# Carrying the residual in PSUM from one transformer layer to the next

**Profiler page.** The page is one execution under the profiler, slowest core; times in us unless marked ns, Lnnn a source line. Parts: engine busy times, 40 slices in busy tenths (PEclk is TensorE's granted clock), DMA queues, the critical chain, the costliest instruction groups (busy, mean ns, idle before and its releaser), DMA issues.

```text
span 596.8 us, 9856 instructions; the slowest of 8 cores (593.6 to 596.8 us)
## 1 busy us (share of the span) xinstructions
PE 555.9 (93%) x3144; PEld 364.1 (61%) x3144; DVE 492.9 (83%) x874; ACT 425.8 (71%) x1033; POOL 360.0 (60%) x324
## 2 busy tenths in 40 slices
PE   8999999998899988999999998979989979799988
PEld 4878878533335333358788785657656746577666
DVE  5898989689996899958988887987897458968985
ACT  5778887587635876277788876887686666966875
POOL 3779999269962799707899992734351105401521
DMA  6422252100000000040000000370140003301400
GB/s 183 129 88 81 80 125 88 51 0 0 1 0 0 1 1 0 0 146 2 2 0 2 1 2 18 125 231 3 68 137 2 1 0 122 83 1 54 125 28 18
DMA packets 13539, 29.81 MB, mean 50 GB/s; under 512 B 2608, under 2 KB 3376, under 8 KB 12976
## 3 DMA queue, kind: packets, MB, share of 16 engines
q1 hardware_dynamic: 13344, 29.12, 16.1%
q10 hardware_dynamic: 144, 0.07, 0.0%
HBM read 16.86 MB, written 0.26 MB: 29 GB/s over the span
## 4 chain that ended last, share of the span: by engine, by line
PE 62%; DVE 18%; ACT 10%; issue 6%; POOL 2%; DVEq 0%; POOLq 0%; ACTq 0%
PE banks L405 7%; PE banks L409 6%; PE banks L406 6%; PE banks L862 5%; DVE hs_mamba L1161 4%; ACT Pr L2028 4%; PE banks L425 3%; PE banks L429 3%; PE banks L427 3%; PE banks L1875 2%; PE banks L165 2%; PE banks L1785 2%; PE banks L1862 2%; PE banks L1843 2%; DVE ffn_raw L1178 2%
## 5 line engine op out<-in xcount | busy, mean ns | idle before, releaser
L611 POOL TENSOR_TENSOR hlm<-hm,hhm 128x512 fp32r<-128x512 f32 x88 | 120.1, 1368 | 6.0 <-ACT hhm L515 6.0
L2152 POOL TENSOR_TENSOR kf<-rot_a,rot_c 128x512 f32<-128x512 f32 x16 | 20.6, 1286 | 101.4 <-DMA rot_c<-rot_b 101.3
L405 PE MATMUL banks<-xhm,wghm 128*128 128x512 f32 x184 | 73.1, 397 | 1.9 <-DVE hm L280 1.0
L1118 POOL TENSOR_TENSOR dBu_mamba<-dtu_mamba,Bs_mamba 128x1024 f32<-128x1024 f32 x30 | 70.2, 2356 | 6.3 <-ACT Bs_mamba L956 3.1
L409 PE MATMUL banks<-xlm,wghm 128*128 128x512 f32 x184 | 72.7, 395 | 0.4 <-DVE xlm L1589 0.4
L286 DVE TENSOR_TENSOR gum<-banks,sgm 128x512 f32<-128x512 f32 x88 | 60.3, 687 | 14.8 <-ACT sgm L504 11.4
L1161 DVE TENSOR_TENSOR_SCAN hs_mamba<-banks,dBu_mamba 128x1024 f32<-128x1024 f32 x32 | 72.3, 2279 | 0.2
L406 PE MATMUL banks<-xhm,wglm 128*128 128x512 f32 x184 | 72.1, 392 | 0.0
L504 ACT ACTIVATE sgm<-banks 128x512 f32<-128x512 f32 x92 | 54.3, 593 | 22.2 <-PE banks L409 21.9
L515 ACT ACTIVATE hhm<-hm 128x512 fp32r<-128x512 f32 x88 | 55.3, 629 | 16.5 <-DVE hm L294 14.4
L294 DVE TENSOR_TENSOR hm<-banks,gum 128x512 f32<-128x512 f32 x88 | 59.3, 681 | 6.5 <-POOL hlm L611 5.6
(11 more groups left out here) (250 smaller groups left out, 1350.9 us busy)
## 6 DMA issues: line engine op xcount, KB each, us to landing
expert_raw<-in_experts SPq DMA_DIRECT2D x22, 384.0 KB, 3.2
rot_c<-rot_b SPq DMA_DIRECT2D x64, 128.0 KB, 2.1
V<-V SPq DMA_DIRECT2D x28, 128.0 KB, 2.3
ffn_raw<-in_ffn SPq DMA_DIRECT2D x2, 1109.0 KB, 8.2
rot<-in_consts SPq DMA_DIRECT2D x2, 1024.0 KB, 11.3
mamba_w<-in_mamba SPq DMA_DIRECT2D x2, 696.0 KB, 7.0
ffn_vec<-in_ffn SPq DMA_DIRECT2D x2, 453.5 KB, 7.4
expert_raw<-in_experts SPq DMA_DIRECT2D x2, 192.0 KB, 4.9
```

The source lines that it names most:

```text
L405: pe.matmul(ps[:, bank, :], lhsT=wgh[:, s, at:at + P], rhs=xh[:, :], start=True, stop=False)
L611: pool.tensor_tensor(hl[:, j % RING, :], h[:, j % HRING, :], hh[:, j % RING, :].bitcast(F32), ALU.subtract).then_inc(low.sem, 1)
L1118: pool.tensor_tensor(dBu[:, slot, :, :], dtu[:, :, :], Bs[:, slot, :].unsqueeze(1).to_broadcast([P, HALF, T]), ALU.mult).then_inc(driven.s ...
```

**Timings so far.**

| | before |
|---|---|
| median of three runs | 599.64 us (597.22 to 599.98) |
| the profiled execution, its own time | 598.58 us |
| its span on the slowest core (core 1) | 596.8 us |
| spans of the eight cores | 593.6 to 596.8 us |
| TensorE busy | 555.9 us (93%) |
| Vector busy | 492.9 us (83%) |
| Scalar busy | 425.8 us (71%) |
| GpSimd busy | 360.0 us (60%) |
| share of the chain that ended last | TensorE 62%, Vector 18%, Scalar 10%, issue 6% |

**Task.**

```python
def shift_token(t):
    t1, t2 = jnp.split(t, 2, axis=-1)
    t2 = jnp.pad(t2, ((0, 0), (1, 0), (0, 0)))[:, :-1]
    return jnp.concatenate([t1, t2], axis=-1)

def _layer(x, wqkv, qs, ksc, wo, lg, lb, w1, b1, w2, b2):
    h = shift_token(x)
    q, k, v = jnp.split(h @ wqkv, 3, axis=-1)
    ...
    x = x + o @ wo
    h = shift_token(x)
    h = (h - mu) / jnp.sqrt(var + 1e-05) * lg + lb
    a, g = jnp.split(h @ w1 + b1, 2, axis=-1)
    h = a * jax.nn.gelu(g, approximate=False)
    x = x + h @ w2 + b2
    return x
```

**Change tried.** In the first layer of a pair TensorE now puts the residual into the down product's PSUM region itself, by a product of the identity with `XR` (`carry`), and the down product accumulates on it. The shifted tile is no longer written at the joins. Scalar makes the lower 64 partitions of the next layer's high part straight from PSUM, adding the bias; Vector makes the upper 64 partitions, shifted by one token, straight from PSUM. The low part is made by two Vector instructions for each half, which read PSUM again. `keep` reads PSUM and the bias alone. The first layer of each pair still gets its own input in the old way.

```diff
@@ layer_phase, tensor
                     if u == 0:
                         pe.wait_ge(front_high.sem, front_high.at(HALVES))
+                        if front_upper is not None:
+                            pe.wait_ge(front_upper.sem, front_upper.at(HALVES))
...
+                def carry(s):
+
+                    if layer == 0:
+                        pe.wait_ge(scaled.sem, scaled.at(s + 1))
+                        pe.matmul(ps[:, NORMED[s], W:2 * W], lhsT=pr.ident[:, :], rhs=XR[:, half[s]], start=True, stop=False)
+
                 def plain_down(u):
...
-                    last = pe.matmul(out, lhsT=w2[0:m, c * P:(c + 1) * P], rhs=hm[0:m, u, :], start=(c == 0),
-                                     stop=(c == C - 1))
+                    last = pe.matmul(out, lhsT=w2[0:m, c * P:(c + 1) * P], rhs=hm[0:m, u, :],
+                                     start=(c == 0 and layer == 1), stop=(c == C - 1))
...
+                carry(0)
                 up_product(0)
                 up_product(1)
                 up_product(2)
                 up_product(3)
                 up_product(4)
+                carry(1)
                 plain_down(0)
                 up_product(5)
                 plain_down(1)
@@ scalar
                     act.wait_ge(entry.shifted.sem, entry.shifted.at(s + 1))
-                    act.activation(hTh[:, half[s]], XS[:, half[s]], ACT.Copy).then_inc(front_high.sem, 1)
+                    if entry.carried is not None:
+                        c, at, bias = entry.carried(s)
+                        act.activation(hTh[0:DH, half[s]], c[0:DH, :], ACT.Identity,
+                                       bias=bias[0:DH]).then_inc(front_high.sem, 1)
+                    else:
+                        act.activation(hTh[:, half[s]], XS[:, half[s]], ACT.Copy).then_inc(front_high.sem, 1)
@@ vector
-                def shift_new(s):
-
-                    dve.wait_ge(dn.sem, dn.at(s + 1))
-                    dve.scalar_tensor_tensor(out=XS[0:DH, half[s]], in0=ps[0:DH, NORMED[s], W:2 * W], scalar=b2[0:DH],
-                                             in1=XR[0:DH, half[s]], op0=ALU.add, op1=ALU.add)
-                    hi = min(T, (s + 1) * W + 1)
-                    dve.scalar_tensor_tensor(out=XS[DH:P, s * W + 1:hi], in0=ps[DH:P, NORMED[s], W:W + hi - s * W - 1],
-                                             scalar=b2[DH:P], in1=XR[DH:P, s * W:hi - 1], op0=ALU.add,
-                                             op1=ALU.add).then_inc(new_shifted.sem, 1)
-
-                for s in range(HALVES):
+                def upper_high(s):
+
+                    c, at, bias = entry.carried(s)
+                    dve.wait_ge(entry.shifted.sem, entry.shifted.at(s + 1))
+                    dve.tensor_scalar(hTh[DH:P, at], c[DH:P, 0:at.stop - at.start], bias[DH:P], None,
+                                      ALU.add).then_inc(front_upper.sem, 1)
+
+                def carried_low(s):
+
+                    c, at, bias = entry.carried(s)
                     dve.wait_ge(front_high.sem, front_high.at(s + 1))
-                    dve.tensor_tensor(hTl[:, half[s]], XS[:, half[s]], hTh[:, half[s]].bitcast(F32),
-                                      ALU.subtract).then_inc(front_low.sem, 1)
+                    dve.scalar_tensor_tensor(out=hTl[0:DH, half[s]], in0=c[0:DH, :], scalar=bias[0:DH],
+                                             in1=hTh[0:DH, half[s]].bitcast(F32), op0=ALU.add, op1=ALU.subtract)
+                    dve.wait_ge(front_upper.sem, front_upper.at(s + 1))
+                    dve.scalar_tensor_tensor(out=hTl[DH:P, at], in0=c[DH:P, 0:at.stop - at.start], scalar=bias[DH:P],
+                                             in1=hTh[DH:P, at].bitcast(F32), op0=ALU.add,
+                                             op1=ALU.subtract).then_inc(front_low.sem, 1)
+
+                if entry.carried is not None:
+                    upper_high(0)
+                    carried_low(0)
+                    upper_high(1)
+                    carried_low(1)
+                else:
+                    for s in range(HALVES):
+                        dve.wait_ge(front_high.sem, front_high.at(s + 1))
+                        dve.tensor_tensor(hTl[:, half[s]], XS[:, half[s]], hTh[:, half[s]].bitcast(F32),
+                                          ALU.subtract).then_inc(front_low.sem, 1)
                 entry.keep(dve)
...
-                if layer == 0:
-                    shift_new(0)
-                    shift_new(1)
-                else:
+                if layer == 1:
                     finish(0)
                     finish(1)
@@ keep, and what the layer hands on
-                dve.scalar_tensor_tensor(out=XR[:, half[s]], in0=ps[:, NORMED[s], W:2 * W], scalar=b2,
-                                         in1=XR[:, half[s]], op0=ALU.add, op1=ALU.add).then_inc(fin.sem, 1)
+                dve.tensor_scalar(XR[:, half[s]], ps[:, NORMED[s], W:2 * W], b2, None, ALU.add).then_inc(fin.sem, 1)
+
+        def carried(s):
+
+            return ps[:, NORMED[s], W:2 * W], slice(s * W + 1, min(T, (s + 1) * W + 1)), b2
...
-                Entry(new_shifted, fin, keep) if layer == 0 else None)
+                Entry(dn, fin, keep, carried) if layer == 0 else None)
```

More of the change, by code:

```diff
@@ L1485 @@
     keep: object
+    carried: object = None
 class LayerBuffers:
@@ L1621, in layer_phase @@
         front_low = pr.step("f_shifted_low", HALVES)
+        front_upper = pr.step("f_shifted_upper", HALVES) if entry.carried is not None else None
         proj = pr.step("projected", 2 * PAIRS)
@@ L1669, in layer_phase @@
         fin = pr.step("added", HALVES)
-        new_shifted = pr.step("f_shifted", HALVES) if layer == 0 else None
         base_built = pr.step("base_built", 2)
@@ L2430, in layer_phase @@
             base_built.end()
-        else:
-            new_shifted.end()
+        if front_upper is not None:
+            front_upper.end()
         for step in (front_high, front_low, proj, squared, rotp, rota, *swapped, rotb, knorm, ksd, kroot,
```

**Estimate beforehand.** The prediction took the joins to be bound by the last gelu, Scalar's table load and then Vector's low passes; 599.64 + 1.3 (second join) + 1.0 (first join) = 601.9 us, range 599.8 to 603.6.

**After the run.** Run time stayed within half a per cent, up by 0.39%.

The changed kernel takes 602.06 us against 599.84 us (medians of 13 runs each; the comparison leaves disturbed runs out). The ratio is 1.0039, with a 95% interval of 1.0025 to 1.0052: slower by 2.3 us, at least 1.5 and at most 3.1 us. The profiled execution took 602.88 us. A reader of the page sees little of it.

What follows compares the result with a forecast made beforehand.

Steps and rivals of the forecast that it cites:

- The shorter chain of high parts would not count: At both joins, the shorter chain replacing 1.5 us counts only if the table load does not move (598.6 us).
- Four identity instructions at 0.22 us, 0.9 us ahead of the last gelu: In each first layer, two identity products of two instructions add 0.9 us ahead of the last up product, delaying gelu.
- The table load of 1.28 us then stands in front of Scalar's first high half: At the second join, Scalar's load behind the gelu ends at about 542.9 instead of 541.99, before its first high half.
- Vector's queue puts two low passes ahead of the second half's upper high part, and two behind: At the second join, Vector's 0.98, 0.43 and 0.98 us follow Scalar's 0.43 us, ending at about 545.7.
- 1.3 us at the second join, 1.0 us at the first, where Vector's weight splits leave TensorE slack: Third pass of the first projection starts 1.3 us later at the second join; 1.0 us is taken at the first.
- The sum holds the two joins and nothing else: Whole kernel: only the two joins' delays are added, 599.64 + 1.3 + 1.0 = 601.9 us.

**Why the prediction of a small loss was right.**

The prediction was 601.9 us, a loss of 2.3 us. The changed kernel takes 602.06 us and its loss is 2.3 us by the ratio (1.0039, 1.0025 to 1.0052).

A join is here the stretch from the residual addition of a first layer's second half of tokens to the first rotation in the layer behind it; there are two, and times of the form "9.35 us" count from that addition. The third pass is the pass of the first projection that reads the low parts.

The main cause: the two identity products of each first layer stand on TensorE ahead of the last up product. They push back the last gelu, the table load of Scalar behind it and so the first high half, by 0.73 us at the first join and 0.80 us at the second (the load started at 9.35 us against 8.62 and 8.55 us). With the identity products taken out (the residual left out with them) the joins fell by 0.73 and 0.81 us; with the same products and the first down product moved behind the last up product they fell by 0.76 and 0.84 us, though the down product ended no sooner (11.05 us behind the residual addition against 11.00). That makes 1.5 of the 2.54 us that the joins lost. The other 1.0 us is the new route to the high and low parts: without the identity products the joins still took 0.38 and 0.62 us more than before.

Step by step:

- **The shorter chain of high parts would not count.** Right. The chain looked 1.5 us long and reducible (two Vector shifts and a Scalar copy). Its replacement is done only when Scalar is through with its table load, and the projection also needs the low parts. When Vector made both upper high parts first, the first projection started 1.02 us sooner, its third pass did not move (13.60 us) and the kernel took 602.09 us.
- **Four identity instructions at 0.22 us, 0.9 us ahead of the last gelu.** The price was right (0.43 us for a product of two instructions), the shift a little smaller, 0.73 and 0.80 us. The rest, 0.1 us, fits short gaps that TensorE had there before (0.1 us inside the first up product of the first join, on core 1).
- **The table load of 1.28 us then stands in front of Scalar's first high half.** Right: 1.28 us, and the half starts 0.01 us behind it. The Trainium skill, "ScalarE: Activation LUTs", section "What ACT_TABLE_LOAD costs", gives about 1283 ns for the load, which this trace confirms, and another 1.38 us of drain for every switch of the set, of which the trace shows nothing: the load starts 0.02 us behind the last gelu.
- **Vector's queue puts two low passes ahead of the second half's upper high part, and two behind.** Right: these five passes take 0.48, 0.49, 0.40, 0.47 and 0.50 us in the chain. Before, Vector had nearly the same amount to do at a join (four shift passes and two low passes), but the first two shifts needed nothing from Scalar and ran while the table was loaded. Now only one pass can: Vector sat idle for 0.78 us. With the identity products kept and the old shift put back, the joins were 0.59 and 0.63 us shorter than in the changed kernel.
- **1.3 us at the second join, 1.0 us at the first, where Vector's weight splits leave TensorE slack.** Right for the third pass of the first projection (1.32 and 1.00 us), and for the slack: before, a weight split of 0.72 us stood ahead of Vector's last two products for the down product, which ended at 10.42 us at the first join and at 10.19 us at the second; with the change it ended at 10.99 and 11.00 us. The step that was mis-sized is that I ended the account there. The third pass now starts after a wait; Scalar follows 0.54 us behind its start where it followed 0.44 us behind, so the first rotation comes 1.43 us later at the second join and 1.11 us at the first. That term was 0.2 us in all.
- **The sum holds the two joins and nothing else.** Wrong, and it hid the step above. In the third transformer layer a Vector instruction on 128x8 elements took 0.95 us before on all cores, since it started 0.3 us behind an addition of GpSimd and ended with it. After the change it came first on seven of eight cores and took 0.17 us; about 0.6 us came back. The medians of the traces then give 2.0 us of loss, and 2.8 us on the core where the collision stayed; the measured 2.3 us lies between. With GpSimd held behind that instruction in both kernels the traces differ by the full 2.5 us, while the times (599.52 and 601.31 us) are too coarse to tell. That the sum of the prediction met the time to 0.2 us is in part luck: 0.2 us of loss and 0.6 us of gain were both left out, and the interval of the measured loss, 1.5 to 3.1 us, is wide.

Why GpSimd's addition came later relative to Vector is in the traces, but no run tests it. It started 0.13 us behind the landing of its transfer, 0.26 to 1.09 us after it was free itself; before, it did not wait. The transfer was issued 3.11 us ahead of the Vector instruction in either kernel; it took 2.08 us before on all cores and 2.93 to 3.77 us after. The 16384-byte packet of the queue that the profile calls instruction began 0.2 to 1.3 us behind the issue after the change, and the transfer landed 1.4 to 1.7 us behind the end of that packet. Without identity products (three kernels, 24 cores) such a packet began 1.56 us behind the issue at the earliest, and the transfer took 2.08 or 2.09 us; with them (five kernels, 40 cores) it began 0.1 to 1.3 us behind the issue, and the transfer took 2.69 to 3.77 us. So it looks as if the change moved an instruction packet into the transfer, which freed Vector by accident. Whether the eight added TensorE instructions moved the packet stays open.

**What to carry to other kernels.**

Work added to an engine is priced by who waits behind it at that place: 0.87 us of TensorE work ahead of the last gelu cost 0.8 us for each join through a table load that two other engines needed, and the same work behind the last up product left that path alone. When a tile in SBUF is replaced by direct reads of PSUM, list which passes could run early because they needed only one finished input; here the count of Vector passes hardly changed, but the early ones were lost. Follow a chain to the last operand that the consumer needs (the low parts), not to the first.

**What the hardware showed beside this.**

- A Vector instruction with two inputs in SBUF that starts behind a GpSimd addition is held until that ends: 505.24 + 0.95 = 506.19 us against 504.90 + 1.27 = 506.17 us. Its time in the profile then counts as busy, 0.95 us for a 128x8 operation that takes 0.17 us alone. The Trainium skill, "SBUF — State Buffer", section "Who interferes with whom", says that such an instruction contends with a GpSimd instruction that reads SBUF, and that whoever starts first keeps the port; both traces agree, and holding GpSimd back made it 0.17 us on all cores.
- The transfers with an instruction packet in their first part took longer. Of the 512 transfers into `rot_c` on the eight cores before the change (128 KB each), 21 had a packet of queue q8 begin within 1.3 us of their issue; they took 2.36 to 3.73 us, and the median of the other 491 was 2.04 us. After the change it was 30 transfers with 2.33 to 3.77 us and a median of 2.03 us for the other 482. Some of the others were as slow (up to 3.9 us), so this is not the only cause; and no run moved a packet on purpose.
- Halving the partitions saves Vector nothing: the low pass from PSUM takes 0.48 us for 64 partitions by 256 elements, and the product behind the gelu, the same operation with one input in PSUM, took 0.48 us over 128 partitions and over 85.
- Dropping the residual from the later update of `XR` (two inputs instead of three) did not shorten it: two passes took 0.88 us before and after.
